# Graph attention on eight cores: exponentials made with the keys on partitions, from a second score product on top of a copied adjacency

## Chip, cores and metric

One Trainium2 chip, all 8 cores. The 16 batches are divided two to a core, so each core runs the same program on its own data. The time is the device time of the slowest core in microseconds (us).

## What is computed

For each batch, with 512 nodes and 384 features in 12 heads of 32:

```python
q = (x @ Wq.T).reshape(B, N, 12, 32)
k = (x @ Wk.T).reshape(B, N, 12, 32)
v = (x @ Wv.T + bv).reshape(B, N, 12, 32)
a = einsum('bnhd,bmhd->bhnm', q, k) * 384 ** -0.5 + adj[:, None]
pad_mask = all(a == 0, axis=-1)          # a row of zeros only gives an output of zeros
a = nan_to_num(softmax(where(pad_mask[..., None], -inf, a), axis=-1))
o = einsum('bhnm,bmhd->bnhd', a, v).reshape(B, N, 384)
out = layernorm(x + o @ Wo.T + bo)       # eps 1e-5
```

The adjacency `adj` is (16, 512, 512) in float32 and is added to the scores of all heads.

## The kernel before

Names used below: K, Q, V and O are the four weight matrices; TensorE is PE, VectorE is DVE, ScalarE is ACT, GpSimd is POOL, and SyncE (SP) issues the DMAs.

The work of a core is 2 batches x 3 groups of 4 heads x 4 tiles of 128 query rows x 4 heads = 96 units. A group of heads has 16 units. The order of a unit's work, `for s in range(TOTAL)` on each engine, is written out by hand; beside the units, tables name the step at which a piece of other work is issued (`CHUNKS` for the projections, `PV_AT` for the value product, `RECIP_AT`, `DIVIDE_AT`, `ROUND_AT` and so on). Every engine works its instructions off in that order, and semaphores alone tie them together.

One unit:

1. `scores` (L610): PE makes 128 queries x 512 keys in a PSUM bank, one matmul over 96 rows. The rows are three stacked 32-row blocks of q and k split into a high and a low part (`kq_stack`, filled by 12 DMAs for each group).
2. `row_max` (L832): DVE adds the adjacency rows, writes the sum to `p_rows` in SBUF and gives the negated row maximum `neg_max`.
3. `exponential` (L739): ACT makes exp(p - max) in place and, with an accumulator, the row sum.
4. `turn_p` (L621): PE transposes the four 128x128 blocks into a bank of `turn_bank`, so that the keys lie on partitions.
5. `take_pt`: DVE (L971, the 44 units of `VECTOR_UNITS`) or ACT (L787, the other 52) copies the bank to `pt`.
6. `weigh_v` (L641): for each block m of 128 keys and each of the 4 heads PE multiplies v with `pt` into `o_bank`.

The row sums' reciprocals are made on DVE, spread on POOL (`spread`, which also finds the rows of zeros, with `lin` and `adj_sum`), transposed by PE (`turn_recip`, L592) and multiplied into the output (`divide_o`). ACT and POOL split the result in a high and a low part, and three products for each of three feature blocks (L513) give the output projection. All projections (K, Q, V, O) take such triples: high x high, high x low, low x high. POOL makes the low parts of the V weights, of two of the K/Q pieces and of O (`w_low_part`, L406). DVE adds the residual and makes the row statistics; POOL normalises batch 0, DVE batch 1.

The kernel begins with the first K and Q projections (L544), and its first scores (L604) take the parts of q and k directly, without the stack: `DIRECT = 4` units. The first exponential follows the first row maximum.

## Time and profile before

| | |
|---|---|
| median of 2 runs | 163.7 us (163.47 to 163.94) |
| span of the profiled execution, slowest core | 164.3 us |
| spans of the 8 cores | 160.3 to 164.3 us |

The page gives the profiled execution by its span alone, from the first to the last instruction; no time of its own stands beside it. That span is 0.6 us above the median of the runs.

In the profile's rows a line such as "start us, us, engine line op out<-in" gives when an instruction began, how long it lasted, and what it wrote and read. Instructions of one engine can overlap, so the distance from one start to the next is the engine's pace, and it can be shorter than one duration.

### The profile page before, as it was taken

Reading aid. Unit: us, or ns where it says so; the run is one execution under the profiler, and the core shown is the slowest. Engines: PE = TensorE matmul, PEld = TensorE weight load, DVE = VectorE, ACT = ScalarE, POOL = GpSimd, SP = SyncE. Lnnn points to the kernel's source line nnn. Section 1 sums busy time; section 2 is a strip of 40 time slices with the busy share of each in tenths; the row PEclk is TensorE's granted clock in tenths of the full one; section 3 lists DMA queues with packets and bytes.
Section 4 is the critical chain, followed back from the end, with each engine's and each line's share of the span. In section 5 each row is a group of like instructions: output and inputs, shape, how many; then the busy total and the mean of one; then the engine's idle time right before and its main releaser. Section 6 shows DMA issues by size and latency. Waiting matters only on the chain.

```text
span 164.3 us, 3454 instructions; the slowest of 8 cores (160.3 to 164.3 us)
## 1 busy us (share of the span) xinstructions
PE 154.2 (94%) x1023; PEld 115.7 (70%) x1023; DVE 127.9 (78%) x329; ACT 121.8 (74%) x293; POOL 51.5 (31%) x92
## 2 busy tenths in 40 slices
PE   7699959999999999999999999999999999999960
PEld 2277749988846888747886759984778855868760
DVE  0457464989898999736978938998979997898793
ACT  3457448789866999986999968987979976897200
POOL 2004202200999285100052000951002881173112
PEclk9999996999999999999999999999999999999995
DMA  4897999991169502658509730004940111001022
GB/s 162 189 279 204 225 269 225 253 221 57 16 218 212 133 4 51 141 150 190 178 6 249 173 91 0 0 4 91 205 93 0 48 47 55 0 2 48 4 96 96
DMA packets 10674, 19.23 MB, mean 117 GB/s; under 512 B 1696, under 2 KB 4768, under 8 KB 10656
## 3 DMA queue, kind: packets, MB, share of 16 engines
q1 hardware_dynamic: 10656, 19.01, 45.9%
q8 instruction: 9, 0.15, 0.4%
q14 instruction: 9, 0.07, 0.1%
HBM read 8.00 MB, written 1.57 MB: 58 GB/s over the span
## 4 chain that ended last, share of the span: by engine, by line
PE 85%; DMA 8%; SPq 2%; ACT 2%; DVE 1%; issue 1%; POOLq 0%; POOL 0%; ACTq 0%
PE turn_bank L621 27%; PE chunk_bank L513 22%; PE score_bank L610 14%; PE o_bank L641 14%; DMA kq_stack<-kq_parts 4%; DMA x_cols<-x_t 3%; PE score_bank L513 3%; PE chunk_bank L592 2%; PE chunk_bank L567 1%; PE chunk_bank L544 1%; SPq L340 1%; PE turn_bank L544 1%; SPq L302 1%; POOLq L179 0%; DVE kq_parts L854 0%
## 5 line engine op out<-in xcount | busy, mean ns | idle before, releaser
L739 ACT ACTIVATE p_rows<-p_rows,neg_max 128x512 f32<-128x512 f32 x96 | 68.7, 717 | 11.0 <-DVE neg_max L832 10.6
L832 DVE CUSTOM_DVE_ANT_0 p_rows<-score_bank,adj_rows 128x512 f32<-128x512 f32 x96 | 64.1, 683 | 3.5 <-PE score_bank L610 3.4
L621 PEld LDWEIGHTS turn_bank<-ident,p_rows 128*128 128x128 f32 x384 | 46.0, 142 | 19.9 <-ACT p_rows L739 9.5
L621 PE MATMUL turn_bank<-ident,p_rows 128*128 128x128 f32 x384 | 59.3, 277 | 0.0
L610 PE MATMUL score_bank<-kq_stack 96*128 96x512 f32 x92 | 40.4, 440 | 1.8 <-DMA kq_stack<-kq_parts 1.8
L787 ACT ACTIVATE pt<-turn_bank 128x512 f32<-128x512 f32 x52 | 30.7, 591 | 11.6 <-PE turn_bank L621 10.6
L971 DVE COPY pt<-turn_bank 128x512 f32<-128x512 f32 x44 | 30.2, 687 | 7.6 <-PE turn_bank L621 7.1
L641 PE MATMUL o_bank<-pt,v_rows 128*32 128x512 f32 (+1 forms) x224 | 23.5, 537 | 0.0
L610 PEld LDWEIGHTS score_bank<-kq_stack 96*128 96x128 f32 x92 | 17.7, 192 | 3.0 <-issue 2.1
L739 ACT ACTIVATION_READ_ACCUMULATOR p_rows<-p_rows,neg_max 128x1 f32 x96 | 18.2, 190 | 0.0
L456 POOL TENSOR_TENSOR ot_lo<-o_cols,ot_hi 128x512 fp32r<-128x512 f32 x3 | 3.9, 1292 | 31.6 <-ACT ot_hi L778 31.6
L641 PEld LDWEIGHTS o_bank<-pt,v_rows 128*32 128x32 f32 x224 | 5.8, 109 | 9.7 <-issue 8.8
L513 PE MATMUL chunk_bank<-xt_hi,w_hi 128*128 128x512 f32 x27 | 12.4, 459 | 0.0
L406 POOL TENSOR_TENSOR w_lo<-pt,w_hi 128x384 fp32r<-128x384 f32 (+1 forms) x3 | 4.7, 1562 | 23.5 <-ACT w_hi L731 23.5
L513 PE MATMUL chunk_bank<-w_hi,xt_hi 128*128 128x384 f32 x27 | 11.3, 420 | 0.0
L456 POOL TENSOR_TENSOR xt_lo<-o_cols,xt_hi 128x512 fp32r<-128x512 f32 (+1 forms) x3 | 3.3, 1104 | 24.5 <-ACT xt_hi L778 24.5
L513 PE MATMUL chunk_bank<-xt_hi,w_lo 128*128 128x512 f32 x27 | 10.7, 395 | 0.0
L513 PE MATMUL chunk_bank<-xt_lo,w_hi 128*128 128x512 f32 x27 | 10.6, 392 | 0.0
L513 PE MATMUL chunk_bank<-w_hi,xt_lo 128*128 128x384 f32 x27 | 9.5, 352 | 0.0
L513 PE MATMUL chunk_bank<-w_lo,xt_hi 128*128 128x384 f32 x27 | 9.5, 351 | 0.0
L849 DVE TENSOR_TENSOR kq_parts<-chunk_bank,kq_parts 128x512 fp32r<-128x512 f32 x6 | 4.2, 692 | 5.2 <-ACT kq_parts L753 5.1
L832 DVE DVE_READ_ACCUMULATOR2_ANT neg_max<- 128x1 f32 x96 | 8.0, 83 | 0.0
(111 smaller groups left out, 210.4 us busy)
## 6 DMA issues: line engine op xcount, KB each, us to landing
kq_stack<-kq_parts SPq DMA_DIRECT2D x72, 128.0 KB, 3.1
adj_rows<-adj SPq DMA_DIRECT2D x8, 256.0 KB, 5.4
x_cols<-x_t SPq DMA_DIRECT2D x6, 256.0 KB, 7.8
resid<-x SPq DMA_DIRECT2D x2, 768.0 KB, 5.1
out<-resid SPq DMA_DIRECT2D x8, 192.0 KB, 1.9
pt<-w SPq DMA_DIRECT2D x6, 192.0 KB, 6.8
pt<-w SPq DMA_DIRECT2D x1, 576.0 KB, 8.8
resid<-w SPq DMA_DIRECT2D x1, 576.0 KB, 6.6
```

The lines of the kernel that those rows point to most:

```text
L406: nc.gpsimd.tensor_tensor(w_lo[:, w, :, cols], w_raw(i), w_hi[:, w, :, cols].bitcast(F32), ALU.subtract).then_inc(w_lo_by_pool, 1)
L456: nc.gpsimd.tensor_tensor(lo[:, g, cols], o_cols[:, cols], hi[:, g, cols].bitcast(F32), ALU.subtract).then_inc(o_lo_ready, 1)
L513: last = pe.matmul(dst, left[i][:, t, left_cols], right[j][:, t, right_cols], start=(t == 0 and i == j), stop=(t == G - 1 and i == 1))
L544: return pe.matmul(bank[:, :], weight(w)[part][:, t, 0:P], x_part[:, t, :], start=(t == 0 and part == 0 and x_part is xt_hi), stop=(t == G ...
L610: pe.matmul(bank[:, :], q_stack[:, slot, a, rows], k_stack[:, slot, a, :], start=True, stop=True).then_inc(scores_done, 1)
L621: last = pe.transpose(turn_bank[u % TURN_BANKS][:, m * P:(m + 1) * P], p_rows[:, u % SLOTS, m * P:(m + 1) * P], ident[:, :])
L641: last = pe.matmul(o_bank[a * HD:(a + 1) * HD, sum_cols(i)], v_rows[:, m, head:head + HD], keys, start=(m == 0), stop=(m == NT - 1), tile_ ...
L739: nc.scalar.activation(p_rows[:, u % SLOTS, :], p_rows[:, u % SLOTS, :], ACT.Exp, bias=neg_max[:, u:u + 1], scale=-1.0, accum_out=row_sum[ ...
L787: nc.scalar.activation(pt[:, h % PT_SLOTS, a, :, n2 * P:(n2 + 1) * P], turn_bank[u % TURN_BANKS][:, :].rearrange("p (m n) -> p m n", m=NT) ...
L832: nc.vector.tensor_tensor_reduce(p_rows[:, u % SLOTS, :], score_bank[u % SCORE_BANKS][:, :], adj_rows[:, t, :], -1.0, BIG, ALU.add, ALU.mi ...
L849: nc.vector.tensor_tensor(kt_lo[:, slot, :], bank[:, :], kt_hi[:, slot, :].bitcast(F32), ALU.subtract).then_inc(kq_lo_ready, 1)
L971: nc.vector.tensor_copy(pt[:, h % PT_SLOTS, a, :, n2 * P:(n2 + 1) * P], turn_bank[u % TURN_BANKS][:, :].rearrange("p (m n) -> p m n", m=NT ...
```

## The change

The exponentials are now made in the layout that the value product wants. For this each unit of 16 in a group exists twice.

- A first score product with queries on partitions (`scores`, or `direct_scores` for all 16 units of the first group) and `row_max` remain, but only `neg_max` is used; the sum goes to a scrap tile `spill` in bf16.
- When the 16 maxima of a group exist, POOL makes a shift (`split_shift`: five small instructions, high and low part), DVE transposes it (`turn_shift`), and SP writes it to a tensor in HBM and reads it back as two more rows under the stacked q (`spread_shift`, two DMAs, the second after the first has landed). The k side has ones there. Rows of zeros get a shift of 3e38, so that their exponentials are 0 (`find_dead`).
- For each unit of 128 keys x 512 queries: ACT copies the transposed adjacency, which is a new input `adj_t`, into a PSUM bank (`seed`); PE adds the second product over 98 rows (`scores_by_key`, `start=False`); ACT makes the exponential from PSUM straight into `pt`.
- The transposes `turn_p`, the copies `take_pt`, the accumulator of the exponential and `turn_recip` are gone.
- The sums over keys: POOL adds three of the four `pt` blocks of a head (`add_pair`, `add_third`), and PE multiplies that and the fourth with ones (`sum_keys`). DVE transposes, inverts and spreads them.

`VECTOR_SEEDS`, the list of seeds that DVE would take, is empty. `pt` keeps 3 slots, each of one key block for four heads. The first score product now runs 25 units ahead (`LAG`), and there are 20 steps before unit 0 in which the maxima of the first group are made (`FIRST_STEP = -20`). The four sums over adjacency rows for each batch move from DVE to ACT. The stack of the second group is issued from ACT's queue.

```diff
-DIRECT = 4
+SCORE_BANKS = 2
+ST_BANKS = 3
+DIRECT = UNITS
+LAG = 25
+FIRST_STEP = -20
+BURST_AT = [-19, -17, -13, -12]
+PAIRS_AT = [-2, 0, 1, 2, 3, 4, 5, 6]
+W_ROUNDED_AT = {-18: 4, -16: 5, -13: 6, 5: 7}
+SPLIT_AT = {-18: 0, -2: 1, 20: 2, 40: 3, 58: 4, 72: 5}
+W_LOW_AT = {-19: 4, -18: 5, -15: 6, -9: 7}
+VECTOR_SEEDS = []
...
+            def spread_shift(n):
+                sp.wait_ge(shift_ready, n + 1)
+                sp.dma_start(shifts[n].rearrange("j (i q) -> i j q", q=HD), shift_turned[:, :]).then_inc(shift_stored[n], 16)
+                sp.wait_ge(shift_stored[n], 16)
+                wait(sp, st_done, UNITS * (n + 1 - STACK_SLOTS))
+                sp.dma_start(kq_stack[STACK:STACK + SHIFT_ROWS, n % STACK_SLOTS, :, 1, :].bitcast(F32), ...
...
+            def add_pair(n, a):
+                pool.wait_ge(exp_done, UNITS * n + A + a + 1)
...
+                nc.gpsimd.tensor_tensor(p_sum[:, a, :], first, second, ALU.add).then_inc(pair_added, 1)
...
-            def turn_p(u):
-                pe.wait_ge(exp_done, u + 1)
...
+            def scores_by_key(v):
...
+                seeds_wait(pe, v)
...
+                if v % UNITS == 0:
+                    pe.wait_ge(shift_loaded[n], 16)
...
+                pe.matmul(st_bank[v % ST_BANKS][:, :], k_stack[rows, slot, a, columns(m)], q_stack[rows, slot, a, :],
+                          start=False, stop=True, skip_group_check=True).then_inc(st_done, 1)
...
             for s in range(FIRST_STEP, TOTAL):     # PE
+                if s >= 0:
+                    scores_by_key(s)
+                if s in BURST_AT:
+                    direct_scores(BURST_AT.index(s))
+                else:
+                    for u in scores_at(s):
+                        scores(u)
...
+            def seed(v):
+                n, m, a = unit(v)
+                act.wait_ge(adj_cols_loaded[m], 16 * (n // G + 1))
...
+                wait(act, exp_done, v + 1 - ST_BANKS)
+                nc.scalar.activation(st_bank[v % ST_BANKS][:, :], adj_cols[:, m, :], ACT.Copy).then_inc(seeded_by_scalar, 1)
...
+            def exponential(v):
+                act.wait_ge(st_done, v + 1)
...
+                nc.scalar.activation(pt[:, k % PT_SLOTS, a, :], st_bank[v % ST_BANKS][:, :], ACT.Exp).then_inc(exp_done, 1)
...
+                if s >= 0:                         # ACT
+                    exponential(s)
+                    if ST_BANKS <= s + ST_BANKS - 1 < TOTAL and s + ST_BANKS - 1 not in VECTOR_SEEDS:
+                        seed(s + ST_BANKS - 1)
```

How the order of the instructions moves is shown at three places. The first is ACT in the second group of heads; `p_rows` are the exponentials before, and `turn_bank` is the bank of transposed blocks. Before:

```order
L768 ACTIVATE o_cols<-chunk_bank 128x512
L739 ACTIVATE p_rows,row_sum<-p_rows,neg_max 128x512
L787 ACTIVATE pt<-turn_bank 128x4x128
L739 ACTIVATE p_rows,row_sum<-p_rows,neg_max 128x512 x2
L787 ACTIVATE pt<-turn_bank 128x4x128
```

The same place of the changed kernel, where `st_bank` is the bank of the second product:

```order
L799 ACTIVATE st_bank<-adj_cols 128x512
L790 ACTIVATE adj_spill,adj_sum<-adj_rows 128x512
L818 ACTIVATE pt<-st_bank 128x512
L799 ACTIVATE st_bank<-adj_cols 128x512
L846 ACTIVATE ot_hi<-o_cols 128x512
L818 ACTIVATE pt<-st_bank 128x512
```

Before, a unit had one exponential and, in 52 of 96 units, one copy; now every unit has a seed and an exponential, and an adjacency sum stands between them.

The second place is POOL at the kernel's start; the piece of `w_lo` with 1152 columns is that of the V weights. Before:

```order
L401 MEMSET head_mask 32x1 x4
L406 TENSOR_TENSOR w_lo<-pt,w_hi 128x1152
L406 TENSOR_TENSOR w_lo<-pt,w_hi 128x3x128 x2
L406 TENSOR_TENSOR w_lo<-resid,w_hi 128x1152
L434 TENSOR_TENSOR live<-lin,adj_sum 128x16
```

The start of POOL in the changed kernel:

```order
L449 TENSOR_TENSOR w_lo<-pt,w_hi 128x3x128 x2
L470 TENSOR_TENSOR row_sum<-lin,adj_sum 128x16
L473 TENSOR_SCALAR dead<-row_sum 128x16
L480 TENSOR_SCALAR at_zero<-neg_max 128x16
L483 TENSOR_TENSOR at_zero<-at_zero,dead 128x16
L485 TENSOR_TENSOR shift<-neg_max,at_zero 128x16
L490 TENSOR_SCALAR shift_parts<-shift 128x16
L492 TENSOR_TENSOR shift_parts<-shift,shift_parts 128x16
L449 TENSOR_TENSOR w_lo<-pt,w_hi 128x1152
```

The low part of the V weights was POOL's first large instruction and now stands behind the first group's shift, whose first instruction (L480) waits for the 16 maxima.

The third place is PE around step 0. Before, in the main loop:

```order
L610 MATMUL score_bank<-kq_stack 128x512
L621 MATMUL turn_bank<-ident,p_rows 128x128 x4
L513 MATMUL chunk_bank<-xt_hi,w_hi 128x512
L513 MATMUL chunk_bank<-xt_lo,w_hi 128x512
L513 MATMUL chunk_bank<-xt_hi,w_lo 128x512
```

The changed kernel, from step -1 to step 2:

```order
L566 MATMUL chunk_bank<-w_hi,xt_lo 128x384
L689 MATMUL st_bank<-kq_stack 128x512
L674 MATMUL score_bank<-kq_stack 128x512 x2
L566 MATMUL chunk_bank<-w_hi,xt_hi 128x384
L566 MATMUL chunk_bank<-w_lo,xt_hi 128x384
L566 MATMUL chunk_bank<-w_hi,xt_lo 128x384
L689 MATMUL st_bank<-kq_stack 128x512
L674 MATMUL score_bank<-kq_stack 128x512 x2
L689 MATMUL st_bank<-kq_stack 128x512
```

The V projections of batch 0, once spread over steps 0 to 11, stand ahead of the first second product (L689), but for the last triple; and in steps 0 to 6 two first products follow each second one.

## Rows read from the trace of the kernel before

**Rows 1.** The page: span, and busy time of each engine
```profile
span 164.3 us, 3454 instructions; the slowest of 8 cores (160.3 to 164.3 us)
PE 154.2 (94%) x1023; PEld 115.7 (70%) x1023; DVE 127.9 (78%) x329; ACT 121.8 (74%) x293; POOL 51.5 (31%) x92
```

**Rows 2.** The page: the chain that ended last, shares of the span by engine
```profile
PE 85%; DMA 8%; SPq 2%; ACT 2%; DVE 1%; issue 1%; POOLq 0%; POOL 0%; ACTq 0%
```

**Rows 3.** Windows: busy us of each engine, then granted clock (PEclk), DMA share, GB/s
```profile
20.50:24.60 4.10, 2.30 (x15) 1.86 (x15) 2.86 (x9) 1.82 (x6) 0.00 (x0) 0.97 1.05 270
24.60:28.80 4.20, 4.20 (x20) 3.80 (x19) 1.93 (x6) 3.60 (x11) 1.01 (x1) 0.62 0.98 223
50.00:75.00 25.00, 24.97 (x175) 17.98 (x167) 19.38 (x52) 21.91 (x55) 11.17 (x13) 1.00 0.50 116
```

**Rows 4.** Groups of instructions, shapes apart: xcount | busy us, mean ns | idle before
```profile
L739 ACT ACTIVATE p_rows<-p_rows,neg_max 128x512 f32<-128x512 f32 x96 | 68.7, 717 | 11.0 <-DVE neg_max L832 10.6
L787 ACT ACTIVATE pt<-turn_bank 128x512 f32<-128x512 f32 x52 | 30.7, 591 | 11.6 <-PE turn_bank L621 10.6 <-issue 0.2
L971 DVE COPY pt<-turn_bank 128x512 f32<-128x512 f32 x44 | 30.2, 687 | 7.6 <-PE turn_bank L621 7.1
...
L735 ACT ACTIVATE xt_hi<-x_cols 128x512 fp32r<-128x512 f32 x3 | 1.9, 631 | 4.6 <-DMA x_cols<-x_t 4.6
...
L731 ACT ACTIVATE w_hi<-resid 128x1152 fp32r<-128x1152 f32 x1 | 1.2, 1156 | 0.0
```

**Rows 5.** Timeline of ACT from 69.8 us: start us, us
```profile
69.82 0.58 ACT L787 ACTIVATE pt<-turn_bank 128x512 f32<-128x512 f32 x1
70.30 0.72 ACT L739 ACTIVATE p_rows<-p_rows,neg_max 128x512 f32<-128x512 f32 x1
70.91 0.19 ACT L739 ACTIVATION_READ_ACCUMULATOR p_rows<-p_rows,neg_max 128x1 f32 x1
```

**Rows 6.** Timeline of PE, main loop: start us, us
```profile
84.14 0.39 PE L513 MATMUL chunk_bank<-xt_hi,w_lo 128*128 128x512 f32 x1
84.38 0.40 PE L610 MATMUL score_bank<-kq_stack 96*128 96x512 f32 x1
84.61 0.60 PE L621 MATMUL turn_bank<-ident,p_rows 128*128 128x128 f32 x4
84.97 0.42 PE L513 MATMUL chunk_bank<-w_hi,xt_hi 128*128 128x384 f32 x1
85.22 0.34 PE L513 MATMUL chunk_bank<-w_lo,xt_hi 128*128 128x384 f32 x1
85.40 0.33 PE L513 MATMUL chunk_bank<-w_hi,xt_lo 128*128 128x384 f32 x1
...
89.33 1.92 PE L641 MATMUL o_bank<-pt,v_rows 128*32 128x512 f32 x16
91.19 0.65 PE L621 MATMUL turn_bank<-ident,p_rows 128*128 128x128 f32 x4
```

**Rows 7.** Timeline of the kernel's start
```profile
14.04 1.67 PE L604 MATMUL score_bank<-kq_parts 32*128 32x512 f32 x9
...
16.51 0.72 ACT L739 ACTIVATE p_rows<-p_rows,neg_max 128x512 f32<-128x512 f32 x1 [1.12 <-DVE neg_max L832]
...
19.25 0.68 DVE L832 CUSTOM_DVE_ANT_0 p_rows<-score_bank,adj_rows 128x512 f32<-128x512 f32 x1
...
19.85 0.69 DVE L832 CUSTOM_DVE_ANT_0 p_rows<-score_bank,adj_rows 128x512 f32<-128x512 f32 x1
```

**Rows 8.** Groups of POOL, shapes apart
```profile
L456 POOL TENSOR_TENSOR ot_lo<-o_cols,ot_hi 128x512 fp32r<-128x512 f32 x3 | 3.9, 1292 | 31.6 <-ACT ot_hi L778 31.6
...
L406 POOL TENSOR_TENSOR w_lo<-pt,w_hi 128x1152 fp32r<-128x1152 f32 x1 | 2.7, 2667 | 12.5 <-ACT w_hi L731 12.5
...
L438 POOL TENSOR_SCALAR max_zero<-neg_max 128x16 f32<-128x16 f32 x5 | 1.4, 277 | 1.6 <-DVE neg_max L832 1.4
```

**Rows 9.** Timeline of the end: the last exponential and the last tiles
```profile
149.30 0.72 ACT L739 ACTIVATE p_rows<-p_rows,neg_max 128x512 f32<-128x512 f32 x1
...
158.95 0.54 DVE L871 TENSOR_TENSOR resid<-score_bank,resid 128x384 f32<-128x384 f32 x1
...
159.68 0.55 DVE L875 BATCH_NORM_STATS2 bn<-resid 128x6 f32<-128x384 f32 x1
...
161.47 0.48 DVE L897 TENSOR_SCALAR resid<-resid,mv,rstd 128x384 f32<-128x384 f32 x1 [0.44 <-POOL rstd L470]
```

934 lines of the change are left out of this document (479 added, 455 removed).

## The prediction

> **What bounds the kernel now.** I read the page first. PE is busy for 154.2 of 164.3 us, ACT for 121.8 and DVE for 127.9 [rows 1]; busy shares alone would name PE, so I went on to the chain of waits: 85% of the span hangs on PE and 2% on ACT [rows 2]. In the windows PE is busy for 24.97 of 25 us at full clock, ACT for 21.91 [rows 3]. So in the main loop PE is the bound and ACT is close behind. The groups show what each engine does for a unit [rows 4], the two timelines at what pace [rows 5, 6].
>
> The page's busy times can't be added to a pace, as instructions overlap. Pace is start to start. On ACT a copy out of PSUM that lasts 0.58 us is followed after 0.48 us (69.82 to 70.30) [rows 5]. On PE a score product takes 0.23 us (84.38 to 84.61), four transposes 0.36 (84.61 to 84.97), a product of 384 columns some 0.175, one of 512 columns 0.23, and the 16 products of a value block group 1.86, which is 0.465 for one key block of four heads [rows 6].
>
> **PE: what goes and what comes.** For each of 96 units, four transposes (0.36 to 0.4) become one product of 0.23. The 12 + 1 blocks of sums, each four products like a key block of the value product, add 13 x 0.465 = 6 us. In the 96 steps PE then has 96 x 0.23 second products = 22, 80 x 0.23 first ones = 18, K and Q of batch 1 54 x 0.23 = 12.4, V 6.5, output projections 8.4, value product 11.5, sums 6, small ones 1: 86 us. Beside 94% now, PE is no longer the bound.
>
> **ACT: the new bound.** Each unit now has a seed and an exponential [the order of ACT]. The exponential reads PSUM, has no bias column and no accumulator, so its nearest row is the copy out of PSUM: 0.591 us, pace 0.48 to 0.50 [rows 4, 5]. As a cap I take what L739 shows until its accumulator is read, 0.61 (70.30 to 70.91) [rows 5]. The seed goes from SBUF to PSUM, which no row shows; the copy from SBUF to SBUF lasts 0.631 [rows 4], 0.04 more than that out of PSUM, so 0.53; from below I take 0.45. I take 1.00 us for the pair, bounds 0.93 and 1.14. 96 x 1.00 = 96 us. Between them stand, in the 96 steps: 3 roundings of x (1.6), the O weights (L731 lasts 1.156, 1.1 of pace) [rows 4], 3 K chunks with accumulator and the small instruction behind it (0.6 + 0.3 each, 2.8), 3 Q chunks at the pace of a copy (1.5), 4 adjacency sums (0.54 and 0.19 of accumulator each, 2.9), 5 roundings of o (2.6): 12.5 us. So ACT needs 108.5 us from the first to the last exponential; these others are not hidden, since ACT has no idle time to hide them in.
>
> The Trainium skill ("ScalarE: Activation LUTs", What ACT_TABLE_LOAD costs) gives an ACTIVATE with immediates as 186 ns + 0.833 ns an element, overlapping its neighbour by 93 ns, and 93 ns more with a pointer operand. That would be 0.52 us for each of the two, 100 us instead of 96 and a time 4 us later; the row of L739, which has the pointer, agrees with its 717 ns [rows 4]. [...]
>
> **Before step 0.** The first exponential now needs all 16 maxima of the group, where the kernel before needed one. First scores at 14.0 us as before; 12 products instead of 9, the first maximum at about 15.5 [rows 7]. A maximum's pace is 0.60 (19.25 to 19.85) [rows 7]: 16 x 0.6 = 9.7. Between them DVE has two low parts (0.7 each) and a small copy: 27.0 us. POOL's five small instructions behind the last maximum, about 0.3 each with their waits (277 ns for one of the kind) [rows 8]: 28.6. Then two things run beside each other. (a) The shift: transposed, written, read back. I allow 2.2 us for each of the two DMAs, an estimate that no row here bounds better, 33.3; the DMA engines are full there (1.05 share) [rows 3], and 1.05 MB of `adj_t` for this batch have come on top, so up to 38. (b) The V projections of PE: their low weights are POOL's next instruction, 2.67 us [rows 8], so 31.3. PE then has 33 products x 0.175 = 5.8 and two scores, 0.5: 37.6. But PE has run out of work at about 28: its last direct scores wait for the maximum of unit 10 (24 us), and 15 products of 0.23 follow. Rows for such a gap: PE busy for 2.3 of 4.1 us, clock 0.97, and in the 4.2 us behind it the granted clock is 0.62, so mostly the lower level of 1.2 GHz [rows 3]. I add 2.4 us. (b) is the later: step 0 at 40 us, bounds 37 and 44.
>
> **Stalls in the loop.** Steps 0 to 6 carry two first products, each of which needs a bank that DVE's maximum frees: 1.2 us a step on DVE and some V evictions beside 1.0 on ACT, less the x and O roundings that lie there anyway: 1.5 us. POOL waits for the maximum of unit 31, then makes two low parts of x and the first four additions at 1.29 us [rows 8], while the exponentials of steps 12 to 15 wait for one addition each (their `pt` slot): 1.5. Steps in which PE has a projection triple or two, two scores and a value block: 0.23 x 2 + 0.7 + 0.465 and 0.2 for changes of kind; against 1.35 that the three banks allow, some 8 steps lose 0.4: 3.5. Together 6.5, bounds 3 and 15. Other added DMAs (six shifts, the second half of `adj_t`) have several steps to spare in later groups. POOL gets 44 additions, 44 x 1.292 = 57 us, on top of about 30 of its present 51.5 [rows 1, 8], in a loop of 115 us: covered, but thinly.
>
> **The end.** From the last exponential (149.3) to the end it is 15.0 us now, with tiles 0 and 1 added and measured ahead of the last product [rows 9]. Now the sums must be made, transposed, inverted and spread behind the last exponential (about 4.5 us on DVE, in place of a copy and a short value product), after which four tiles, not two, pass through add, statistics and normalisation (0.54, 0.55 and 0.48 each) [rows 9]. I take 15.5 behind the end of the last exponential, bounds 13.5 and 18.
>
> Sum: 40 + 96 + 12.5 + 6.5 + 15.5 = 170.5, and 0.5 from step 0's product to its exponential: 171.0 against a span of 164.3. The span of before stood 0.6 above the median of its runs, so 170.4.
>
> **Rivals.**
>
> *PE's clock falls in the loop.* PE would be busy for 86 of 115 us with a gap in most steps. For it: the clock of 0.62 after a gap [rows 3]. Against it: a step at 1.2 GHz has 0.46 + 0.46 us and whatever chunk, so PE fills up and the clock should come back. If half the steps ran low, each at about 1.25 in place of 1.0 us, 48 x 0.25 = 12: 182.4. [...]
>
> *Not slower.* ACT's pair of seed and exponential takes 0.93 us and nothing else stands in its way: 96 x 0.93 = 89.3, 6.7 us less, which gives 163.7. For it: writing PSUM is not in any row, and the pace of 0.48 could hold for both. From that pace downwards, with all other terms as I took them, the kernel is no slower than before; with a step 0 at 37 already from 0.96. Against it: 0.631 for a read from SBUF [rows 4], and the first exponential moves from 16.5 us [rows 7] to 40.5.
>
> *POOL is the bound.* Its additions read two operands beside a DVE that is busy all the time; if 1.29 us becomes 1.6, POOL needs 44 x 1.6 + 30 = 100 of 115 us, in bunches of eight, and `pt` slots come free late in each group: 6 groups x 4 x 0.3 = 7 us more, 177.6.
>
> **How the numbers follow.** Forecast 0.62 (own range 165 to 178), clock 0.12, not slower 0.17 (0.04 of it faster by over 2%), POOL 0.09. About 2% is what a measurement tells from no change here, 160.4 to 167.0. Of the forecast's own 0.62, 0.04 lies below 167.0. Faster 0.04, same 0.17, slower 0.79. All lower bounds at once (37 + 89 + 12.5 + 3 + 13.5 + 0.5 - 0.6) give 155, all upper ones (44 + 109 + 12.5 + 15 + 18) 198; such runs of one sign are rare, and I take 163 to 183.
>
> **What would show it.** ACT busy without gaps from step 0 on, the chain of waits mostly on ACT; seed and exponential starting 0.48 to 0.53 us apart; the first exponential at 40 to 41 us, behind V projections that waited for POOL's `w_lo`; PE's clock low around 32 to 36. I am wrong if PE still carries the chain, if ACT idles for over 15 us in the loop, or if the first exponential is earlier than 37 us.

## The result and the profile after

The changed kernel takes 191.07 us (median of 2 runs, 190.70 to 191.45), the kernel before 163.7: a ratio of 1.167, 95% interval 1.160 to 1.174. It is slower, as forecast, but by 27 us and not by 7, and the time lies outside the range of 163 to 183. Some executions of a kernel fall into a slower state: the ratios below are formed from the fast ones, and the traces of `seed_narrow`, `adj_narrow` and `shift_act_warm` come from slower ones.

The page of the changed kernel: its span, the busy time of each engine, the granted clock in 40 slices and the chain that ended last.

```profile
span 189.7 us, 3156 instructions; the slowest of 8 cores (184.2 to 189.7 us)
PE 162.9 (86%) x831; PEld 93.9 (50%) x831; DVE 108.6 (57%) x301; ACT 126.8 (67%) x254; POOL 104.6 (55%) x134
PEclk9995799997855999999999999999999999889995
PE 54%; ACT 9%; issue 6%; DVE 2%; ACTq 0%; POOLq 0%; POOL 0%; DVEq 0%
```

PE still carries the chain; ACT, which was to be the bound, has 9%. PE is busy for 162.9 us and not, as the removed transposes had suggested, for much less than the 154.2 of [rows 1]. Each digit of the clock stands for 4.7 us: it is low in the fourth and fifth (14 to 24 us) and in the tenth to thirteenth (43 to 62 us).

Windows of the changed kernel: busy us of PE, PEld (its weight loads), DVE, ACT and POOL, then granted clock, DMA share, GB/s. The last six rows are the six groups of 16 exponentials, each from its first exponential to that of the next group (the sixth to its last exponential).

```profile
14.00:18.00 4.00, 3.30 (x18) 2.47 (x19) 2.61 (x7) 1.14 (x4) 0.00 (x0) 0.52 0.63 181
18.00:22.00 4.00, 4.00 (x20) 2.54 (x19) 1.12 (x5) 0.71 (x3) 0.00 (x0) 0.63 0.88 205
...
52.00:60.00 8.00, 7.97 (x20) 4.74 (x18) 5.92 (x20) 6.82 (x13) 4.50 (x5) 0.50 0.40 112
...
45.67:71.99 26.32, 24.44 (x81) 14.40 (x80) 17.22 (x52) 20.56 (x39) 16.32 (x17) 0.76 0.50 135
71.99:94.82 22.83, 22.60 (x120) 13.56 (x120) 15.74 (x44) 19.73 (x42) 13.10 (x18) 1.00 0.44 112
94.82:115.95 21.13, 20.97 (x111) 12.08 (x112) 15.44 (x42) 19.80 (x43) 17.89 (x20) 1.00 0.50 124
115.95:135.36 19.41, 18.49 (x100) 9.49 (x99) 14.23 (x41) 17.19 (x33) 13.32 (x15) 1.00 0.35 81
135.36:154.54 19.18, 18.40 (x101) 9.65 (x99) 11.38 (x30) 17.11 (x33) 17.01 (x23) 1.00 0.04 13
154.54:174.33 19.79, 17.45 (x103) 7.02 (x107) 3.52 (x8) 15.52 (x32) 11.40 (x15) 0.91 0.08 31
```

In the groups at 72 to 116 us, at full clock, PE is busy for 99% of the time and ACT for 86 to 94%. That is the picture of [rows 3] over again (24.97 and 21.91 of 25). In every group PE is the busier of the two. From the first to the last exponential PE is busy for 122.4 of 128.7 us, and ACT for 109.9 (the sums of the six rows).

Where the 25 us of span come from, by the starts of the exponentials:

| | before | after | predicted |
|---|---|---|---|
| first exponential starts | 16.51 | 45.67 | 40.5 |
| from the first to the last | 132.8 | 128.7 | some 115 |
| from the last to the end | 15.0 | 15.4 | 15.5 |

The loop was to give back 18 us of the later start; it gave back 4.

Timeline of ACT in the loop of the changed kernel: start us, us.

```profile
110.25 0.60 ACT L799 ACTIVATE st_bank<-adj_cols 128x512 f32<-128x512 f32 x1
110.77 0.60 ACT L818 ACTIVATE pt<-st_bank 128x512 f32<-128x512 f32 x1
111.25 0.61 ACT L799 ACTIVATE st_bank<-adj_cols 128x512 f32<-128x512 f32 x1
```

The seed is followed after 0.52 us, the exponential after 0.48: the pair takes 1.00 us. An estimate from the rule of the Trainium skill ("ScalarE: Activation LUTs", What ACT_TABLE_LOAD costs) is 2 x 0.52 = 1.04 us, 4 us more over 96 pairs; the trace has the 0.52 for the seed and less for the exponential.

Timeline of PE in the same stretch.

```profile
111.33 0.39 PE L689 MATMUL st_bank<-kq_stack 98*128 98x512 f32 x1
111.56 0.39 PE L674 MATMUL score_bank<-kq_stack 96*128 96x512 f32 x1
111.89 1.06 PE L702 MATMUL o_bank<-pt,v_rows 128*32 128x512 f32 x8
112.88 0.50 PE L689 MATMUL st_bank<-kq_stack 98*128 98x512 f32 x1
113.22 0.40 PE L674 MATMUL score_bank<-kq_stack 96*128 96x512 f32 x1
```

One key block of four heads, four matmuls in the program, stands here as `x8` and takes 0.99 us (111.89 to 112.88). The product ahead of it and the one behind it take 0.33 and 0.34 us in place of 0.23 (111.56 to 111.89, 112.88 to 113.22), 0.2 together. The prediction had 0.465 for the block.

Groups of the changed kernel: count, busy us, mean ns of one, idle time before and who ended it.

```profile
L818 ACT ACTIVATE pt<-st_bank 128x512 f32<-128x512 f32 x96 | 57.4, 598 | 23.2 <-PE st_bank L689 22.6
L799 ACT ACTIVATE st_bank<-adj_cols 128x512 f32<-128x512 f32 x96 | 57.9, 605 | 5.0 <-issue 5.0
L689 PE MATMUL st_bank<-kq_stack 98*128 98x512 f32 x96 | 45.4, 476 | 6.2 <-ACT st_bank L799 4.2
...
L702 PE MATMUL o_bank<-pt,v_rows 128*32 128x512 f32 x192 | 27.1, 638 | 0.0
```

`L702` has 6 groups x 4 blocks x 4 heads = 96 matmuls in the program and 192 rows in the trace: each stands there twice, while `L689` has its 96 once. So the row `x16` of [rows 6] was two key blocks, 0.93 us each, and not four. ACT waits 22.6 us for the second product, PE 4.2 us for a seed.

Timeline of the start of the changed kernel.

```profile
14.70 0.80 PE L663 MATMUL score_bank<-kq_parts 32*128 32x512 f32 x2 [2.57 <-DVE kq_parts L926]
...
22.25 0.69 DVE L896 CUSTOM_DVE_ANT_0 spill<-st_bank,adj_rows 128x512 bf16<-128x512 f32 x1 [3.14 <-issue]
...
31.64 0.28 POOL L480 TENSOR_SCALAR at_zero<-neg_max 128x16 f32<-128x16 f32 x1 [4.53 <-DVE neg_max L896]
...
33.48 0.67 SPq L373 DMA_DIRECT2D shifts<-shift_turned  x1
40.02 0.67 SPq L376 DMA_DIRECT2D kq_stack<-shifts  x1
...
44.87 0.76 PE L689 MATMUL st_bank<-kq_stack 98*128 98x512 f32 x1 [1.87 <-DMA kq_stack<-shifts]
45.67 0.60 ACT L818 ACTIVATE pt<-st_bank 128x512 f32<-128x512 f32 x1 [5.11 <-PE st_bank L689]
```

PE idles 2.57 us ahead of the first scores, where the kernel before had a K projection; in the 8 us behind that its clock is 0.52 and 0.63, near the lower level of 1.2 GHz. DVE then waits 3.14 us for the next scores, and the last maximum is there at 31.5 us. The shift's write takes 6.5 us (33.48 to 40.02, when the read is issued), the read up to 4.85 (to 44.87), and the first second product waits for it.

This is the slowest core, whose time counts. On the other seven cores of the same execution the first second product starts between 40.5 and 43.1 us. Six of the eight issue it right behind their V products, without a wait; only on the slowest and on one other (0.43 us) does PE wait for the shift.

The end, from the last exponential to the last normalisation, answers to [rows 9].

```profile
174.33 0.60 ACT L818 ACTIVATE pt<-st_bank 128x512 f32<-128x512 f32 x1 [1.69 <-PE st_bank L689]
...
186.56 0.48 DVE L1013 TENSOR_SCALAR resid<-resid,mv,rstd 128x384 f32<-128x384 f32 x1 [0.44 <-POOL rstd L526]
```

Both are 12.2 us apart, as in the kernel before (149.30 and 161.47).

### The profile page after: what moved, and what is told of

Its sections match the earlier page's. It is cut to its first block, busy times and chain, and to the rows that moved or that the text cites. A ratio compares the mean times of both kernels' runs of the same rounds, so it can differ in the third digit from the quotient of the medians.

```text
span 189.7 us, 3156 instructions; the slowest of 8 cores (184.2 to 189.7 us)
## 1 busy us (share of the span) xinstructions
PE 162.9 (86%) x831; PEld 93.9 (50%) x831; DVE 108.6 (57%) x301; ACT 126.8 (67%) x254; POOL 104.6 (55%) x134
## 4 chain that ended last, share of the span: by engine, by line
PE 54%; ACT 9%; issue 6%; DVE 2%; ACTq 0%; POOLq 0%; POOL 0%; DVEq 0%
PE st_bank L689 14%; PE o_bank L702 12%; PE chunk_bank L566 10%; PE score_bank L674 9%; PE chunk_bank L648 6%; ACT st_bank L799 4%; ACT pt L818 4%; PE score_bank L566 2%; PE st_bank L566 1%; DVE resid L985 1%; PE chunk_bank L620 1%; ACT xt_hi L846 1%; POOLq L211 0%; POOL rstd L526 0%; ACT ot_hi L846 0%
## 5 line engine op out<-in xcount | busy, mean ns | idle before, releaser
L896 DVE CUSTOM_DVE_ANT_0 spill<-score_bank,adj_rows 128x512 bf16<-128x512 f32 x87 | 58.8, 688 | 32.8 <-issue 29.2
L818 ACT ACTIVATE pt<-st_bank 128x512 f32<-128x512 f32 x96 | 57.4, 598 | 23.2 <-PE st_bank L689 22.6
L799 ACT ACTIVATE st_bank<-adj_cols 128x512 f32<-128x512 f32 x96 | 57.9, 605 | 5.0 <-issue 5.0
L689 PE MATMUL st_bank<-kq_stack 98*128 98x512 f32 x96 | 45.4, 476 | 6.2 <-ACT st_bank L799 4.2
L689 PEld LDWEIGHTS st_bank<-kq_stack 98*128 98x128 f32 x96 | 19.2, 202 | 39.2 <-ACT st_bank L799 32.1
L500 POOL TENSOR_TENSOR p_sum<-pt 128x512 f32<-128x512 f32 x24 | 30.4, 1289 | 11.6 <-PE chunk_bank L648 7.7
L674 PE MATMUL score_bank<-kq_stack 96*128 96x512 f32 x80 | 35.1, 448 | 1.0 <-DVE neg_max L896 0.7
L702 PE MATMUL o_bank<-pt,v_rows 128*32 128x512 f32 x192 | 27.1, 638 | 0.0
L506 POOL TENSOR_TENSOR p_sum<-p_sum,pt 128x512 f32<-128x512 f32 x20 | 25.2, 1285 | 0.0
L948 DVE STREAM_TRANSPOSE sums_turned<-chunk_bank 128x512 f32<-128x512 f32 (+1 forms) x7 | 4.5, 641 | 18.4 <-PE chunk_bank L648 18.2
L480 POOL TENSOR_SCALAR at_zero<-neg_max 128x16 f32<-128x16 f32 x6 | 1.7, 279 | 14.2 <-DVE neg_max L896 13.8
L896 DVE CUSTOM_DVE_ANT_0 spill<-st_bank,adj_rows 128x512 bf16<-128x512 f32 x9 | 5.9, 687 | 3.7 <-issue 3.7
```

What stands on the lines that cost most here:

```text
L500: nc.gpsimd.tensor_tensor(p_sum[:, a, :], first, second, ALU.add).then_inc(pair_added, 1)
L506: nc.gpsimd.tensor_tensor(p_sum[:, a, :], p_sum[:, a, :], pt[:, (NT * n + 2) % PT_SLOTS, a, :], ALU.add).then_inc(third_added, 1)
L674: pe.matmul(ring[bank_of(u)][:, :], q_stack[0:STACK, slot, a, columns(t)], k_stack[0:STACK, slot, a, :], start=True, stop=True).then_inc(s ...
L689: pe.matmul(st_bank[v % ST_BANKS][:, :], k_stack[rows, slot, a, columns(m)], q_stack[rows, slot, a, :], start=False, stop=True, skip_group ...
L702: last = pe.matmul(o_bank[a * HD:(a + 1) * HD, :], v_rows[:, b, m, head:head + HD], pt[:, (NT * n + m) % PT_SLOTS, a, :], start=(m == 0), ...
L799: nc.scalar.activation(st_bank[v % ST_BANKS][:, :], adj_cols[:, m, :], ACT.Copy).then_inc(seeded_by_scalar, 1)
```

## Experiments

Every run was timed beside the kernel before on the same chip, and the ratio is to that. A "group" is 16 exponentials, from the start of one group's first to the start of the next one's. "First" is the start of the first exponential in us. Both are of the slowest core of the profiled execution, if nothing else is said.

| run | us | ratio (95%) | first | groups 0, 1, 2, 3, 4 |
|---|---|---|---|---|
| changed kernel | 191.07 | 1.167 (1.160 to 1.174) | 45.7 | 26.3, 22.8, 21.1, 19.4, 19.2 |
| after_again | 192.83 | 1.166 (1.160 to 1.172) | 45.8 | 27.6, 22.8, 21.1, 19.4, 19.2 |
| value_narrow | 187.03 | 1.131 (1.123 to 1.138) | 44.1 | 27.7, 20.7, 19.9, 21.4, 17.8 |
| seed_narrow | 189.90 | 1.142 (1.134 to 1.149) | 46.2 | 27.2, 22.8, 20.9, 19.3, 18.0 |
| both_narrow | 183.39 | 1.105 (1.098 to 1.112) | 44.9 | 26.4, 20.2, 18.5, 21.9, 17.2 |
| pool_narrow | 192.57 | 1.161 (1.156 to 1.166) | 43.1 | 29.9, 22.8, 21.2, 19.4, 19.2 |
| value_twice | 206.93 | 1.259 (1.249 to 1.270) | 45.8 | 28.6, 25.1, 23.7, 21.4, 21.7 |
| proj_narrow | 188.92 | 1.141 (1.132 to 1.151) | 46.2 | 26.7, 21.0, 19.7, 19.6, 19.2 |
| loop_warm | 192.37 | 1.159 (1.146 to 1.172) | 43.4 | 26.2, 22.6, 21.1, 19.5, 19.1 |
| kept_warm | 194.82 | 1.182 (1.176 to 1.188) | 49.6 | 26.2, 22.8, 21.1, 19.3, 19.2 |
| shift_early_queue | 195.57 | 1.185 (1.179 to 1.191) | 43.7 | 33.0, 22.8, 21.2, 19.3, 19.1 |
| start_all | 200.53 | 1.215 (1.210 to 1.220) | 54.2 | 26.8, 22.8, 21.1, 19.4, 19.2 |
| shift_act_queue | 201.66 | 1.218 (1.210 to 1.226) | 52.1 | 29.9, 22.8, 21.1, 19.4, 19.2 |
| shift_act_warm | 202.60 | none | 55.7 | 26.8, 22.6, 21.1, 19.5, 19.1 |
| adj_narrow | 188.70 | 1.144 (1.134 to 1.154) | 45.9 | 29.1, 22.8, 20.9, 19.3, 18.0 |
| x_after_shift | 194.71 | none | 43.3 | 32.0, 22.8, 21.1, 19.4, 19.2 |
| dve_quarter | 202.55 | 1.227 (1.219 to 1.235) | 44.3 | 30.5, 26.5, 21.9, 23.3, 20.7 |

Groups 1 to 4 repeat to 0.2 us in all runs that leave the loop's work alone; the start and group 0 don't. Among runs that don't touch the start the first exponential comes between 43.1 and 46.2 us, so single starts are read with 3 us of doubt. The eight cores of one execution differ as much: in the changed kernel they have their first exponential between 41.0 and 45.7 us (median 42.8) and a group 0 of 26.3 to 29.1 us (median 27.0). For two runs no ratio could be formed; only their traces and medians are used.

### The loop: whose work sets its pace

Three edits take work from one engine each, one from two. They are `value_narrow`, with 128 of 512 columns in part of the value products and sums,

```diff
...
+                wide = N if m == 0 else P
-                    last = pe.matmul(o_bank[a * HD:(a + 1) * HD, :], v_rows[...], pt[:, (NT * n + m) % PT_SLOTS, a, :],
+                    last = pe.matmul(o_bank[a * HD:(a + 1) * HD, 0:wide], v_rows[...], pt[:, (NT * n + m) % PT_SLOTS, a, 0:wide],
```

> Leaves out 3/4 of the columns of the value product in key blocks 1 to 3 and of the second (and third) part of the sums, so the output is not the reference's; the number of instructions, the waits and ACT's, DVE's and POOL's work stay. The trace has a key block of four heads as 8 matmul rows in 0.99 us, where I had taken 0.465; this takes some 18 x 0.74 + 6 x 0.8 = 18 us off PE. Theory PE (PE shares the bound of the main loop since a block costs 0.99): first to last exponential from 128.7 to 113 to 119 us, time 176 to 182. Theory ACT (ScalarE's pace and stalls of other origin set the loop): within 3 us of 191.

`seed_narrow`, with 128 of 512 columns in the seeds,

```diff
-                nc.scalar.activation(st_bank[v % ST_BANKS][:, :], adj_cols[:, m, :], ACT.Copy).then_inc(seeded_by_scalar, 1)
+                nc.scalar.activation(st_bank[v % ST_BANKS][:, 0:P], adj_cols[:, m, 0:P], ACT.Copy).then_inc(seeded_by_scalar, 1)
```

> Each seed copies 128 of 512 columns, so the scores of the others lack the adjacency and the output is not the reference's. ACT loses 96 x 0.32 = 31 us. Theory ACT: the time falls by 20 us or more, to 171 or below. Theory PE (PE and ACT share the bound, as products queue in order behind value blocks): falls by 5 to 10 us, to 181 to 186.

`both_narrow`, these two together,

> Value and sum products narrow as in value_narrow, and seeds narrow as in seed_narrow; not the reference's output. Both theories: lower than either alone. If PE and ACT share the loop, more than the sum of the two single gains (30 to 35 us, time 156 to 161); if one alone sets it, the gain is no more than the larger single gain plus 3 us.

and `pool_narrow`, with 128 of 512 columns in 40 of POOL's 44 additions.

```diff
-                nc.gpsimd.tensor_tensor(p_sum[:, a, :], first, second, ALU.add).then_inc(pair_added, 1)
+                w = P if n else N
+                nc.gpsimd.tensor_tensor(p_sum[:, a, 0:w], first[:, 0:w], second[:, 0:w], ALU.add).then_inc(pair_added, 1)
```

> GpSimd's 40 of 44 additions of exponentials after the first group's pairs have 128 of 512 columns, so the sums and the output are not the reference's; about 38 us of POOL work go. Theories PE and ACT: within 2 us of 191. POOL rival of the prediction: 5 us or more faster.

The ratio fell by 0.036 (6 us), 0.025 (4 us), 0.062 (10 us) and 0.006 (within the intervals). So POOL is no bound, and neither a loop that belongs to ACT alone (seeds: 31 us less work, 4 us gained) nor one in which PE's work alone counts (some 18 us less, 6 gained) fits; the 10 us of `both_narrow` are the sum of the two, which is neither of its expectations. The groups say more. Less ACT work gives 0.1 to 0.3 us in groups 1 to 3 and 1.2 us in group 4. Less PE work gives 2.1, 1.2 and 1.4 us in groups 1, 2 and 4, and group 3 gets 2 us longer. Timeline of PE in `value_narrow`, with a narrow block:

```profile
96.57 0.39 PE L675 MATMUL score_bank<-kq_stack 96*128 96x512 f32 x1
96.89 0.43 PE L649 MATMUL chunk_bank<-pt,ones 128*32 128x128 f32 x8
97.25 0.50 PE L690 MATMUL st_bank<-kq_stack 98*128 98x512 f32 x1
```

A narrow block takes 0.36 us, where a wide one takes 0.99. The windows of this run in group 3:

```profile
118.00:120.00 2.00, 1.49 (x5) 0.59 (x4) 1.93 (x6) 2.00 (x5) 2.00 (x3) 1.00 0.87 201
120.00:122.00 2.00, 1.97 (x8) 1.41 (x7) 2.00 (x6) 1.76 (x4) 2.00 (x2) 0.68 0.02 6
122.00:124.00 2.00, 2.00 (x10) 0.20 (x8) 0.87 (x5) 1.09 (x2) 1.83 (x4) 0.50 0.01 4
```

With less to do PE runs into ACT's pace: at 118 to 120 us ACT is busy for all of 2 us and PE for 1.49. Right behind that the clock is 0.68 and 0.50, and a wide block takes 1.87 us in place of 0.99:

```profile
122.43 1.94 PE L704 MATMUL o_bank<-pt,v_rows 128*32 128x512 f32 x8
124.30 0.80 PE L690 MATMUL st_bank<-kq_stack 98*128 98x512 f32 x1
```

Not every core does this. In group 3 of this execution four cores keep a clock of 1.00 and take 18.3 to 18.6 us, 0.8 to 1.1 less than the unedited slowest core; two have 0.91 and 19.7 and 20.0 us; two, the slowest core among them, 0.84 and 21.4. So on the cores that end last a part of what PE is spared comes back as low clock. A run that adds PE work has less of that, so `value_twice` issues three of four value blocks twice:

```diff
-                for a in range(A):
+                again = 1 if m else 0
+                for a, more in [(a, k < again) for k in range(again + 1) for a in range(A)]:
...
```

> Issues the value product of the second to fourth key block of each group twice (so their share of the output is doubled): 18 more blocks of four heads at 0.99 us, 18 us more on TensorE, spread evenly over the loop. Theory TensorE bounds the loop: 15 to 18 us more than the unedited kernel, ratio to before 1.26 to 1.28. Theory ScalarE bounds the loop (TensorE has slack): under 6 us more, ratio at most 1.20. Between the two if the bound changes from stretch to stretch.

It costs 0.093 x 165 = 15 us, within the 15 to 18 of "TensorE bounds the loop". Its group of value products has 72 more matmuls and 144 more rows:

```profile
L703 PE MATMUL o_bank<-pt,v_rows 128*32 128x512 f32 x336 | 41.9, 610 | 0.0
```

Groups 1 to 4 get 2.3, 2.6, 2.0 and 2.5 us longer for three blocks each: 0.67 to 0.87 us a block stay on the path. `proj_narrow` asks whether the differences between groups are the projections of batch 1.

```diff
+                        wide = x_of != 1 or (t == 0 and i == j)
+                        into = dst if wide else dst[:, 0:P]
+                        taken = right_cols if wide else slice(right_cols.start, right_cols.start + P)
-                        last = pe.matmul(dst, left[i][:, t, left_cols], right[j][:, t, right_cols],
+                        last = pe.matmul(into, left[i][:, t, left_cols], right[j][:, t, taken],
```

> Batch 1's K, Q and V projections have 128 of their columns in eight of nine products (so its scores and values are mostly wrong): 11.7 us less on TensorE, 2.7 of it in group 0, 4.5 in group 1, 3.6 in group 2, 0.9 in group 3. Theory uneven TensorE work: the groups of 16 exponentials, now 26 to 27, 22.8, 21.1, 19.4, 19.2 us, become 24, 18.5 to 19.5, 18 to 19.5, 18.5 to 19.4, 19.2; ratio 0.045 to 0.06 lower. Theory clock (TensorE's freed time becomes holes and its clock falls in them, as in value_narrow): one or two of these groups gain nothing and the ratio is 0.02 to 0.03 lower. Theory ScalarE: all within 0.5 us of now.

Groups 1 and 2 fall from 22.8 and 21.1 to 21.0 and 19.7 us. That is the uneven work, though they stop 1.5 and 0.2 us above the upper ends of what was expected. The clock is 1.00 in both groups, so it isn't the low clock; ACT is busy for 19.3 us in each of them, so that in group 2, at 19.7 us, it is the limit now. Group 0 doesn't gain on the slowest core (its median over the cores falls from 27.0 to 26.0), and the ratio fell by 0.025 only, half of what the theory of uneven work gave.

### Can VectorE take seeds?

```diff
-VECTOR_SEEDS = []
+VECTOR_SEEDS = list(range(5, TOTAL, 4))
```

> VectorE writes every fourth seed (23 of 96) in place of ScalarE; the exponentials stay. Takes 23 x 0.52 = 12 us from ScalarE and puts 23 x 0.6 = 14 us on VectorE. Theory ScalarE is the bound of the loop: 6 to 12 us less, ratio 1.09 to 1.13. Theory TensorE is the bound of the loop at full clock and ScalarE second: 1 to 3 us less (narrow seeds, which took 31 us from ScalarE, gave 4), ratio 1.15 to 1.16. If VectorE's maxima set the pace in the first group: up to 3 us more.

No expectation held: 10 us slower. Timeline of the second product in this run:

```profile
135.20 0.56 PE L689 MATMUL st_bank<-kq_stack 98*128 98x512 f32 x1 [0.97 <-DVE st_bank L904]
```

In the stretch from 72 to 176 us the weight loads of the second product wait for DVE's seed in 14 places, 11.7 us together, and PE itself stands idle for it in 8, for 4.6 us: the seed stands in DVE's order behind the maxima, and PE, which works in order, stands behind the seed. The granted clock of groups 1 and 3 is 0.94 and 0.93 here. DVE has free time in this kernel, but not at the moment at which the seed is due.

### The first group: is it the clock?

The clock is 0.50 in 52 to 60 us. `loop_warm` fills the holes there with two matmuls a step that nobody reads:

```diff
             for s in range(FIRST_STEP, TOTAL):
+                if 1 <= s <= 8:
+                    keep_warm(2)
```

> Adds two matmuls whose result nobody reads to each of steps 1 to 8, where TensorE waits for VectorE's maxima. Theory clock (the holes of the first steps let the clock fall to half for some 15 us, and that makes the first group 26 us long): the clock stays at full speed through 60 us, first group 19 to 22 us, ratio 0.025 to 0.04 lower. Theory maxima (in these steps the two maxima a step and the V evictions on VectorE set the pace, whatever TensorE's clock): first group within 1.5 us of 26.3, ratio within 0.01.

Its windows:

```profile
52.00:60.00 8.00, 7.88 (x37) 4.10 (x38) 6.10 (x19) 8.00 (x16) 5.13 (x8) 1.00 0.12 27
```

Its clock stays at 1.00 and the group takes 26.2 us, as without. That looks as if the clock cost nothing, but another wait has taken its place. Between the first two exponentials lie 3.74 us, where the changed kernel has 2.24, as PE waits for the stacked q and k of the next group:

```profile
45.41 0.48 PE L674 MATMUL score_bank<-kq_stack 96*128 96x512 f32 x1 [1.82 <-DMA kq_stack<-kq_parts]
...
47.14 0.60 ACT L820 ACTIVATE pt<-st_bank 128x512 f32<-128x512 f32 x1 [3.14 <-PE st_bank L689]
```

From the second exponential on to the first of group 1 it is 22.4 us, against 24.1 in the changed kernel. The same stretch takes 22.4 us on six of the eight cores here, and 23.9 to 26.6 us on the sixteen cores of the two unedited executions. So at full clock these steps are 1.7 us shorter on the slowest core, and some 3 on the median one. The fillers themselves are 16 x 0.22 = 3.5 us of work, so more of the low clock's cost can hide in them; the 4 to 7 us that the theory of the clock asked for are neither shown nor excluded. From 52 to 60 us ACT is busy for all of 8 us: at full clock it is the limit there, with its roundings of x and of O's weights between seeds and exponentials.

Further on, in the PE timeline of the same run:

```profile
60.41 0.40 PE L689 MATMUL st_bank<-kq_stack 98*128 98x512 f32 x1
...
63.34 0.40 PE L689 MATMUL st_bank<-kq_stack 98*128 98x512 f32 x1
```

Between two second products lie 2.93 us, filled by nine products of a K and a Q projection and one first product; ACT waits 1.81 us at the next exponential. Earlier in the group second products start 1.1 to 1.9 us apart (49.44, 51.12, 52.51, 54.40, 55.55) at full clock. Whether DVE's two maxima a step have a part in that isn't shown: ACT idles there once, for 0.68 us.

### The start: shift, transfers, fillers

All edits here put one thing earlier or somewhere else. `after_again` is the changed kernel beside them.

> The changed kernel once more, with no edit, on the chip and in the rounds of the next three, so that they can be compared with it. All theories: ratio to before 1.160 to 1.174. Its profile should again show the first exponential after the seeds near 45 us and the TensorE clock near half speed for most of 50 to 62 us.

`kept_warm` fills three holes of the start:

```diff
             first_pair()
+            keep_warm(11)
             for s in range(FIRST_STEP, TOTAL):
+                if s == -8:
+                    pe.wait_ge(lin_read, 2)
+                    keep_warm(12)
+                if s == 0:
+                    keep_warm(14)
```

> Adds 37 matmuls whose result nobody reads (11 behind the first pair, 12 ahead of step -8, 14 ahead of step 0), so that TensorE doesn't stand idle in the holes of the start. Nothing else is changed. Theory clock (the holes of the start are what lets TensorE's clock fall at 14 to 22 us and at 50 to 62 us, and the half clock there costs some 3 and 7 us): ratio to before 1.11 to 1.13, first group of 16 exponentials in 20 to 22 us instead of 26. Theory transfers (the first second product waits for the shift's two DMAs, whatever the clock is, and the clock after it falls by itself): ratio within 0.01 of the unedited one; first exponential still at 44 to 46 us.

Both theories missed. The clock did stay at full speed at 14 to 22 us:

```profile
14.00:18.00 4.00, 3.83 (x28) 2.02 (x26) 2.38 (x4) 2.76 (x9) 0.00 (x0) 1.00 0.34 120
18.00:22.00 4.00, 4.00 (x26) 2.76 (x25) 3.01 (x12) 1.88 (x6) 0.34 (x1) 1.00 0.87 203
```

The 16th maximum came at 30.4 us, in the unedited kernel at 31.5. But the first exponential came 4 us later: the 37 fillers are 8 us of work on an engine that has to work in order. The V products started 7.0 to 8.7 us behind the last maximum, where the unedited kernel has 4.3, and the last set of fillers stands between them and the first second product for another 3 us. The clock of group 0 fell all the same, from 57 to 67 us, and the group stayed at 26.2 us.

`shift_early_queue` puts the shift's two transfers ahead of six loads of the adjacency and of x (its expectation counts 12), and V's low part ahead of the shift on POOL.

```diff
-SPLIT_AT = {-18: 0, -2: 1, 20: 2, 40: 3, 58: 4, 72: 5}
+SPLIT_AT = {-14: 0, -2: 1, 20: 2, 40: 3, 58: 4, 72: 5}
...
             load_adj_cols(0, 0)
+            spread_shift(0)
...
-            spread_shift(0)
```

> The two small DMAs of the first shift are issued on SP's queue ahead of the 12 loads that stood between it and them, and GpSimd makes V's low part ahead of the first shift. Theory transfers (the shift's write and read took 6.5 and 4.8 us because they shared the DMA engines with the loads queued ahead): they take 2 to 3 us each now, first exponential at 40 to 42 us, ratio 0.02 to 0.03 lower than the unedited one. Theory V products (step 0 is held by the chain from V's low part): V products end about 3 us sooner, so first exponential at 42 to 43 us. If neither holds the start: first exponential within 1 us of the unedited one.

SP's queue in this run:

```profile
34.27 0.67 SPq L373 DMA_DIRECT2D shifts<-shift_turned  x1
36.31 0.67 SPq L376 DMA_DIRECT2D kq_stack<-shifts  x1
37.02 1.78 SPq L354 DMA_DIRECT2D adj_cols<-adj_t  x3
38.84 2.23 SPq L341 DMA_DIRECT2D x_cols<-x_t  x3
```

and the window ahead of the shift's read, with a DMA share of 0.03:

```profile
32.00:36.00 4.00, 3.40 (x15) 2.51 (x13) 1.16 (x5) 1.23 (x4) 1.73 (x7) 0.86 0.03 6
```

The write takes 2.04 us and not 6.5, which is near the 2.2 of the prediction, but SP waits for the shift and issues nothing meanwhile: the DMA engines stand idle, and the last loads of the adjacency and those of x are issued at 37.0 and 38.8 us, where the unedited kernel had issued x at 25.6. They then share the engines with the stacked q and k, for which PE waits 1.98 and 3.69 us. The start comes at 43.7 us, 2 us earlier and within the doubt, and the first group loses 7. The Trainium skill ("DMA: Bandwidth & Descriptors", Anatomy of one DMA — SWDGE (gpsimd) path) has a fixed cost of about 2.0 us for each transfer that GpSimd issues; these runs agree for transfers that SP issues, with 2.04 us and, in `x_after_shift`, 2.03, on engines that are not full.

`start_all` is both edits together.

> The edits of the last two together. If clock and transfers are two separate costs, the gains add: first exponential at 38 to 41 us, first group in 20 to 22 us, ratio 0.06 to 0.08 below the unedited one (some 10 to 13 us). If they hide one another, the ratio is that of the better one alone, within 0.005.

They neither add nor hide one another: the first exponential comes at 54.2 us.

`shift_act_queue` issues the two transfers from ACT's queue.

```diff
-            spread_shift(0)
...
+                if s == -3:
+                    act.wait_ge(shift_ready, 1)
+                    nc.scalar.dma_start(shifts[0]..., shift_turned[:, :]).then_inc(shift_stored[0], 16)
+                if s == -1:
+                    act.wait_ge(shift_stored[0], 16)
+                    nc.scalar.dma_start(kq_stack[STACK:STACK + SHIFT_ROWS, 0, :, 1, :]..., shifts[0]...).then_inc(shift_loaded[0], 16)
```

> The first shift's write and read are issued on ScalarE's queue (the write behind its first Q chunks, the read ahead of its last stack transfers) instead of SP's; the order of GpSimd is that of the unedited kernel. Nothing that SP issues waits for the shift any more. Theory queue (in the unedited kernel the two took 6.5 and 4.8 us because they stood behind 2 MB of loads on SP's own queue; moving them ahead of the loads made those late instead): the shift lands by 39 to 41 us, the transfers that SP issued behind it start 8 to 10 us earlier, the first exponential comes at 43 to 44 us, when V's products end, and the ratio falls by 0.01 to 0.02. Theory full engines (all 16 DMA engines are busy then, whatever queue): the shift still lands at 43 to 46 us and the ratio stays within 0.005.

```profile
34.31 0.96 ACTq L880 DMA_DIRECT2D shifts<-shift_turned  x1
...
42.48 0.67 ACTq L883 DMA_DIRECT2D kq_stack<-shifts  x1
...
51.28 0.76 PE L688 MATMUL st_bank<-kq_stack 98*128 98x512 f32 x1 [5.99 <-DMA kq_stack<-shifts]
```

The write takes up to 8.2 us and the read up to 8.8, longer than on SP's queue. SP now issues the 12 transfers of the third group's stack at 33 us, into the same 16 DMA engines, whose share is 1.03 to 1.06 from 36 to 52 us. That is the side of "full engines", and worse than it expected. With `loop_warm`'s edit on top:

> The last two edits together. If start and first group are two separate costs, the gains add: ratio 0.035 to 0.06 below that of the unedited kernel. If the clock falls as before once the transfers are out of the way, it is that of the edit on the queue alone within 0.005.

It is no better (202.6 us median, the read of the shift ends at 54.9).

`adj_narrow` is `seed_narrow` with loads of 128 of 512 columns,

```diff
-                sp.dma_start(adj_cols[:, m, :], adj_t[b, m * P:(m + 1) * P, :])
+                sp.dma_start(adj_cols[:, m, 0:P], adj_t[b, m * P:(m + 1) * P, 0:P])
```

> Loads 128 of 512 columns of the transposed adjacency and seeds only these (so the exponentials' mask is mostly missing). It is seed_narrow (ratio 1.142) with 0.8 MB less to transfer ahead of step 0. Theory backlog: 0.8 MB at some 210 GB/s is 3.7 us, but V's products end at 43 us, so the first exponential comes at 43 to 44 us in place of 46.2, and the transfers behind it earlier by 3 to 4 us; ratio 1.12 to 1.135. Theory place in the queue: the shift waits for whatever is issued ahead, first exponential within 1 us of 46.2, ratio 1.14.

and `x_after_shift` lets three loads pass behind the shift.

```diff
-            for t in range(G):
-                load_x(1, t)
             spread_shift(0)
+            for t in range(G):
+                load_x(1, t)
```

> SP issues batch 1's three loads of x behind the first shift instead of ahead of it. Theory place in the queue: the shift's write and read land 3 to 4 us earlier, first exponential at 43 to 44 us, when V's products end, and as x is not needed before step 3, the ratio falls by 0.01. Theory backlog: what stands behind the shift (x, then the stack of group 2) comes as much later, so the first group gets 2 to 5 us longer and the ratio is within 0.005 or higher by up to 0.02.

`adj_narrow` gave nothing on the slowest core (45.9 us and 1.144 against 46.2 and 1.142), so 0.8 MB less ahead of step 0 isn't worth 3.7 us there; the median of the eight cores came 1.5 us earlier (41.4 against 43.0). `x_after_shift` has its write in 2.03 us, and no core waits for the shift any more. Its first exponential comes at 43.3 us, inside the doubt of 3 us, and its first group takes 32.0 us: PE waits 4.6 us for the stacked q and k of the next group. Those are issued from ACT's queue, and the three loads and SP's 12 transfers for the third group, issued from 36.4 us on, share the DMA engines with them; in the unedited kernel SP's 12 started at 40.7. Another core takes 31.6 us, the other six 26.0 to 28.4. On the slowest core start and group 0 together end at 72.0 and 73.3 us in the unedited kernel and at 75 to 82.5 in every edit of the transfers.

## Why the prediction was right or wrong

**Right: the direction, and ACT's share.** Seed and exponential take 1.00 us as summed, ACT is busy for 109.9 us from the first to the last exponential where 108.5 were forecast, the end takes 14.8 us behind the last exponential's end (15.4 from its start) for 15.5, and POOL is no bound (`pool_narrow`). "Not slower" needed a pair of 0.93 us or less, which isn't there.

**Wrong: "0.465 for one key block of four heads".** This term is the main failure. The row behind it [rows 6] was read as 16 products, four key blocks; the trace shows two rows for each of these matmuls, so it was eight, two key blocks. At 0.99 us the 37 blocks cost 37 x 0.525 = 19 us more than forecast, and 37 x 0.2 = 7 us more for the slower products around them, which the prediction counted in 8 steps only: 86 + 19 + 7 = 112 us of PE in the loop, against 108.5 of ACT. So "PE is no longer the bound" falls. `value_twice` shows it (15 us for 18 more blocks), and the trace has PE busy for 122.4 us in the loop, low clock included. The Trainium skill ("FP8 and Floating Point Precision", TensorE Precision Notes) has true FP32 as four passes through the array; an estimate from it is four times the 0.23 us of one product, 0.92 us, and the rows agree with 0.93 and 0.99. Before, the same error hid in a PE that was full anyway: the kernel before has the work of 24 such blocks, and the change adds 13.

**Wrong with it: ACT as the limit everywhere.** Even 112 us of PE don't make 128.7. PE's work is uneven: batch 1's projections lie in groups 0 to 2 (`proj_narrow`: 1.8 and 1.4 us less in groups 1 and 2). By the windows PE is the busier engine in each group: 22.6 us against ACT's 19.7 and 21.0 against 19.8 in groups 1 and 2, which are PE's; 18.5 and 18.4 against 17.2 and 17.1 in groups 3 and 4. Those last 19.4 and 19.2 us are no floor of ACT's: with a quarter of the seeds' columns group 3 stays and group 4 falls by 1.2 us. PE is idle there for 0.8 to 0.9 us a group, half of it or more in waits for a seed of ACT's.

**Undersized: "stalls 6.5 us".** Group 0 alone takes 26.3 us for 16 units where group 4 takes 19.2. `loop_warm` divides it in part: the low clock, 1.7 us on the slowest core and some 3 on the median one, or more; and 1.8 us of waiting behind the nine projection products. Ahead of the second exponential other cores of the changed kernel also wait, up to 2.3 us, for the stacked q and k of the next group, which the prediction didn't have. It had two maxima a step at 1.5 us, the steps crowded with products at 3.5, and the clock in the loop as a rival only. How the rest of group 0 divides stays open.

**Too low: "step 0 at 40 us".** It was 44.87. The maxima were late by 4.5 us (31.5 for 27.0), through the hole of 2.57 us and the low clock behind it, which the prediction placed at 28 instead of 14 us; the V products ran at full clock (35.88 to 43.0) and won back most of its 2.4 us. The shift's two transfers, 2.2 us each in the sum, took 6.5 and up to 4.85; the range had them up to 38 us. The last 1.87 us were theirs. On six of the eight cores the V products are the later of the two, as the prediction had it, with step 0 at 40.5 to 43.1 us; on the slowest core it is the shift. What was saved there by moving transfers came back as waits for other transfers in group 0. Only `loop_warm` ended start and first group earlier on the slowest core, at 69.6 us for 72.0 and 73.3, and its time is the same within the intervals.

**The rival "PE's clock falls in the loop"** named a real thing: 0.50 at 52 to 60 us. It did not cost the 12 us it was given: `loop_warm` got 1.7 us back on the slowest core and its fillers can hide 3.5 more. It also eats a part of the gain once PE is relieved (`value_narrow`, group 3).

No version tried comes near the kernel before.
